# Low halves of the attention weights summed over key chunks by GpSimd ahead of the norm

### What is the reference?

```python
q, k, v, g = xn @ Wq, xn @ Wk, xn @ Wv, xn @ Wg        # 16 query heads, 8 key heads, width 128
log_g = log_sigmoid(GATE_OFFSET + g)
logG = cumsum(log_g, axis=1)
a = (q @ k.T / sqrt(d)) ** 2
a = where(causal, a * exp(logG[:, :, :, None] - logG[:, :, None, :]), 0)
norm = sum(a, axis=-1) + 1e-6
s = ((a @ v) / norm) @ Wc + bc
x = x + s * silu(moe_32_experts(xn))                   # and a second layer: recurrent mixer, 16 experts
```

### What was edited?

For each head GpSimd adds the low halves of a over the key chunks into a new tile a_sum, for the queries 128 to 511 of each query head (for queries 0 to 127 there is only the first chunk). These are seven additions in a head, in its queue behind the second weight split and ahead of the next head's mask. The norm makes the four high products in a row, then one low product for the first 128 columns from a_lo, waits for low_summed, and ends with one low product of 384 columns from a_sum. The low products of a norm take 512 columns where they took 1,280.

```diff
--- before.py
+++ after.py
@@ -232,6 +232,7 @@
         v_hi, v_lo = sb("v_hi", [P, TT, HKV * DH], F32R), sb("v_lo", [P, TT, HKV * DH], F32R)
         qk_hi, qk_lo = sb("qk_hi", [P, REP + 1, T], F32R), sb("qk_lo", [P, REP + 1, T], F32R)
         a_hi, a_lo = sb("a_hi", [P, REP * CAUSAL], F32R), sb("a_lo", [P, REP * CAUSAL], F32R)
+        a_sum = sb("a_sum", [P, REP, T - P], F32R)
         h_hi, h_lo = sb("h_hi", [P, H_SLOTS, T], F32R), sb("h_lo", [P, H_SLOTS, T], F32R)
         y_hi, y_lo = sb("y_hi", [P, Y_SLOTS, T], F32R), sb("y_lo", [P, Y_SLOTS, T], F32R)
         logits0, logits1 = sb("logits0", [P, TT, LOG0]), sb("logits1", [P, TT, E1])
@@ -341,6 +342,7 @@
             "rt_logit rt_score_ready rt_gates rt_turned rt_copied rt_stored0 rt_stored1 rt_steps rt_scaled rt_ln rt_root")
         v_proj, v_hi_ready, v_ready, v_copied, v_ready1 = sems("v_proj v_hi_ready v_ready v_copied v_ready1")
         g_loaded = sem("g_loaded")
+        low_added, low_summed = sems("low_added low_summed")
         (decay_raw, decay_ready, qk_proj, qk_hi_ready, qk_ready, scored, decayed, squared, a_ready,
          summed, weighed, logged, inv_raw, fixed, y_hi_ready, y_ready, out_ready, out_added) = sems(
             "decay_raw decay_ready qk_proj qk_hi_ready qk_ready scored decayed squared a_ready "
@@ -613,8 +615,9 @@
                 for j, (_, width) in enumerate(CHUNKS):
                     at = A_AT[j, q]
                     pe.matmul(norm_ps[:, T - width:T], ones_r[:, :], a_hi[:, at:at + width], start=(j == 0), stop=False)
-                    mm = pe.matmul(norm_ps[:, T - width:T], ones_r[:, :], a_lo[:, at:at + width], start=False, stop=(j == TT - 1))
-                mm.then_inc(summed, 1)
+                pe.matmul(norm_ps[:, 0:P], ones_r[:, :], a_lo[:, A_AT[0, q]:A_AT[0, q] + P], start=False, stop=False)
+                pe.wait_ge(low_summed, i + 1)
+                pe.matmul(norm_ps[:, P:T], ones_r[:, :], a_sum[:, q], start=False, stop=True).then_inc(summed, 1)
 
             def weigh(h, q):
 
@@ -1539,6 +1542,36 @@
                     pool.affine_select(out=there, in_=there, compare_op=ALU.is_ge, fill=0.0, base=0, pattern=[[1, P]],
                                        channel_multiplier=-1).then_inc(decay_ready, 1)
 
+            added = Chain(pool, low_added)
+
+            def low(j, q, first, last):
+
+                at = A_AT[j, q] - j * P
+                return a_lo[:, at + first:at + last].bitcast(F32)
+
+            def sums(q, first, last):
+                return a_sum[:, q, first - P:last - P]
+
+            def low_sum0(h):
+
+                pool.wait_ge(a_ready, h * NSCORE + 2)
+                after(pool, summed, (h - 1) * REP + 1)
+                added(pool.tensor_tensor(sums(0, P, T), low(0, 0, P, T), low(1, 0, P, T), ALU.add))
+                pool.wait_ge(a_ready, h * NSCORE + 3)
+                added(pool.tensor_tensor(sums(0, 2 * P, T), sums(0, 2 * P, T).bitcast(F32), low(2, 0, 2 * P, T), ALU.add))
+                pool.wait_ge(a_ready, h * NSCORE + 4)
+                pool.tensor_tensor(sums(0, 3 * P, T), sums(0, 3 * P, T).bitcast(F32), low(3, 0, 3 * P, T), ALU.add).then_inc(low_summed, 1)
+
+            def low_sum1(h):
+
+                pool.wait_ge(a_ready, h * NSCORE + 5)
+                after(pool, summed, (h - 1) * REP + 2)
+                added(pool.tensor_tensor(sums(1, 2 * P, T), low(0, 1, 2 * P, T), low(2, 1, 2 * P, T), ALU.add))
+                added(pool.tensor_tensor(sums(1, 3 * P, T), sums(1, 3 * P, T).bitcast(F32), low(3, 1, 3 * P, T), ALU.add))
+                pool.wait_ge(a_ready, h * NSCORE + 6)
+                added(pool.tensor_tensor(sums(1, P, 2 * P), low(0, 1, P, 2 * P), low(1, 1, P, 2 * P), ALU.add))
+                pool.tensor_tensor(sums(1, 2 * P, T), sums(1, 2 * P, T).bitcast(F32), low(1, 1, 2 * P, T), ALU.add).then_inc(low_summed, 1)
+
             def log_gates():
 
                 link = Chain(pool, log_steps)
@@ -1596,6 +1629,8 @@
                 step = h * (SLOTS + 1)
                 split_ahead(step)
                 split_ahead(step + 1)
+                low_sum0(h)
+                low_sum1(h)
                 if h + 1 < HKV:
                     mask(h + 1)
                 split_wc(h)
```

### Where does the old version spend its time?

How to read it: one execution, slowest core, us unless ns; L and a number is a source line. 1 busy time by engine, 2 the same in 40 slices (tenths; PEclk the granted TensorE clock), 3 DMA queues, 4 the chain that set the end, 5 groups by cost and what they waited for, 6 DMA issues and landing times.

```text
span 391.8 us, 5107 instructions; the slowest of 8 cores (386.3 to 391.8 us)
## 1 busy us (share of the span) xinstructions
PE 365.3 (93%) x1711; PEld 298.3 (76%) x1711; DVE 258.3 (66%) x468; ACT 210.3 (54%) x386; POOL 177.5 (45%) x212
## 2 busy tenths in 40 slices
PE   5898798999999999999999999998999999999993
PEld 4685676887788787787787787787697777888882
DVE  4378866775766775775775875875669949454434
ACT  3447565564664664664664664653668434545431
POOL 2672449357237418319219219720013437645631
PEclk9689999999999999999999999999999999999999
DMA  5403416708715904704904805711002285778301
GB/s 156 107 3 101 109 55 148 160 2 226 194 23 146 180 10 103 206 1 97 202 12 132 174 5 110 195 46 41 0 2 80 61 214 172 143 194 147 108 2 54
DMA packets 17498, 40.38 MB, mean 103 GB/s; under 512 B 2528, under 2 KB 3264, under 8 KB 17472
## 3 DMA queue, kind: packets, MB, share of 16 engines
q1 hardware_dynamic: 17472, 40.05, 41.8%
HBM read 39.40 MB, written 0.64 MB: 102 GB/s over the span
## 4 chain that ended last, share of the span: by engine, by line
PE 58%; DVE 19%; ACT 10%; DMA 6%; issue 3%; POOL 3%; SPq 1%; DVEq 0%; POOLq 0%; ACTq 0%
PE ring_ps L133 12%; PE ring_ps L135 11%; PE ring_ps L134 11%; PE acc_ps L133 5%; PE acc_ps L134 4%; PE acc_ps L135 4%; DMA scratch<-gates 4%; PE one_ps L616 2%; PE one_ps L615 2%; DMA w_raw<-in_w_v 2%; POOL w_lo L1518 2%; DVE one_ps L1275 1%; DVE qk_lo L1254 1%; PE one_ps L133 1%; ACT scratch L908 1%
## 5 line engine op out<-in xcount | busy, mean ns | idle before, releaser
L1518 POOL TENSOR_TENSOR w_lo<-w_raw,w_hi 128x512 fp32r<-128x512 f32 (+2 forms) x65 | 88.9, 1373 | 45.1 <-ACT w_hi L840 41.7
L133 PE MATMUL ring_ps<-xn_hi,w_hi 128*128 128x512 f32 (+1 forms) x208 | 82.7, 398 | 5.6 <-DVE h_lo L1315 4.6
L134 PE MATMUL ring_ps<-xn_lo,w_hi 128*128 128x512 f32 (+1 forms) x208 | 80.7, 388 | 0.0
L135 PE MATMUL ring_ps<-xn_hi,w_lo 128*128 128x512 f32 (+1 forms) x208 | 80.6, 387 | 0.0
L1539 POOL TENSOR_SCALAR_AFFINE_SELECT scratch<-scratch 128x128 f32<-128x128 f32 x32 | 9.3, 293 | 96.3 <-ACT scratch L891 95.4
L133 PEld LDWEIGHTS ring_ps<-xn_hi,w_hi 128*128 128x128 f32 x208 | 39.4, 189 | 16.4 <-DVE h_lo L1315 7.9
L901 ACT ACTIVATE a_hi<-ring_ps 128x512 fp32r<-128x512 f32 (+2 forms) x48 | 25.2, 526 | 43.5 <-DVE ring_ps L1264 43.5
L135 PEld LDWEIGHTS ring_ps<-xn_hi,w_lo 128*128 128x128 f32 x208 | 39.4, 189 | 8.5
L134 PEld LDWEIGHTS ring_ps<-xn_lo,w_hi 128*128 128x128 f32 x208 | 39.4, 190 | 6.5
L1506 POOL CAST w_hi<-w_raw 128x512 fp32r<-128x512 f32 (+1 forms) x43 | 27.9, 649 | 19.9 <-PE acc_ps L135 8.1
L1264 DVE TENSOR_TENSOR ring_ps<-ring_ps,scratch 128x512 f32<-128x512 f32 (+2 forms) x48 | 27.5, 604 | 11.8 <-PE ring_ps L135 11.8
(11 more groups left out here) (234 smaller groups left out, 851.1 us busy)
## 6 DMA issues: line engine op xcount, KB each, us to landing
scratch<-gates SPq DMA_DIRECT2D x24, 512.0 KB, 6.9
w_raw<-in_w_e SPq DMA_DIRECT2D x34, 256.0 KB, 4.8
w_raw<-in_w_e SPq DMA_DIRECT2D x20, 384.0 KB, 4.6
w_raw<-in_w_qk SPq DMA_DIRECT2D x8, 384.0 KB, 4.2
wc_raw<-in_w_c SPq DMA_DIRECT2D x8, 256.0 KB, 4.0
scratch<-g_rows SPq DMA_DIRECT2D x7, 256.0 KB, 7.4
w_raw<-in_w_v SPq DMA_DIRECT2D x4, 256.0 KB, 4.5
w_raw<-in_w_mix SPq DMA_DIRECT2D x3, 256.0 KB, 6.6
```

What stands on the lines that cost most here:

```text
L133: pe.matmul(out, w_hi, x_hi, start=first, stop=False)
L134: pe.matmul(out, w_hi, x_lo, start=False, stop=False)
L135: return pe.matmul(out, w_lo, x_hi, start=False, stop=last)
L1518: ins = pool.tensor_tensor(w_lo[:, p % W_SLOTS, there], w_raw[:, p % RAW_SLOTS, there], w_hi[:, p % W_SLOTS, there].bitcast(F32), ALU.subt ...
```

### How long did it take before?

| | |
|---|---|
| time, median of 3 | 393.58 us (393.05 to 393.86) |
| profiled execution: its time | 393.52 us |
| profiled execution: span of the slowest core | 391.8 us |
| TensorE busy | 365.3 us (93%) |
| VectorE busy | 258.3 us (66%) |
| ScalarE busy | 210.3 us (54%) |
| GpSimd busy | 177.5 us (45%) |
| GpSimd idle ahead of the mask's lines (L1539) | 96.3 us, of which 95.4 until ScalarE's decay (L891) |

### What happened to the run time?

The kernel now needs 0.99% less time.

The changed kernel took 389.71 us (388.46 to 390.4, 4 runs) against 393.47 us of the kernel before beside it, a ratio of 0.9901 with a 95% interval of 0.9872 to 0.993. Measured a second time on another occasion it took 388.6 us against 394.07 us, a ratio of 0.9874 (0.9846 to 0.9903). It is faster by about 1%: 3.8 us in the first comparison and 5.5 us in the second.

What follows compares the result with a forecast made beforehand. TensorE was taken to bound the kernel between 45 and 266 us. 393.58 - 5.9 (dropped columns) + 0.8 (restarts) + 0.7 (first-head wait) + 0.4 (ring waits) = 389.6 us, range 388.2 to 391.6.

Steps and rivals of the forecast that it cites:

- TensorE bounds the attention, so that a product less is time saved: Between 45 and 266 us TensorE was taken as the bound, its longest class of waits there adding up to 3.3 us.
- 0.37 us for each norm, less 0.05 us for a restart at the new wait: Sixteen norms: 768 dropped columns save 5.9 us in all; a possible restart ahead of each last matmul costs 0.8 us.
- The additions of the second query head end 0.7 us ahead of need: GpSimd's adds end near 145.4; the norm begins near 145.5 and reaches the summed low half some 0.6 us later.
- The way to slower: Adds end over 1.5 us later than reckoned in each head, masks and weight splits pushed, near 396 us; slower 0.06.
- A new wait of 0.7 us in the first head: TensorE waits once in the first head: GpSimd's 1.3 us of adds less 0.6 us of high products.
- 0.4 us for waits that a faster TensorE exposes: Ring waits that a faster TensorE exposes were taken to add 0.4 us to the kernel's time.
- The mask and the weight splits are not pushed: GpSimd's mask begins at 145.47 after 13.49 us idle, so the adds fit and push nothing.

### Why was the prediction right, and which terms were off?

It said 389.6 us for a kernel of 393.6 us, 1.0% faster; 389.71 us was measured beside 393.47 us (ratio 0.9901, 0.9872 to 0.993), and in a second comparison the ratio was 0.9874 (0.9846 to 0.9903). The main cause: TensorE has 768 columns less in each norm while it is the bound, 0.35 us in each of the fourteen norms from the second head on, 4.9 us less some 0.3 us of longer waits for VectorE, and GpSimd's additions stand in a stretch in which it was idle. With the additions made but unread the time was that of the kernel before (0.9989, 0.997 to 1.0009). With the short products and no additions the whole gain was there (0.9879, 0.9854 to 0.9903).

- *TensorE bounds the attention, so that a product less is time saved.* Right from the second head on: a middle head fell from 29.23 us to 28.59 us. Wrong in the first head, 29.40 us before and after on a core that no low clock disturbed. The forecast counted sixteen norms and fourteen paid. The rows that tell it stood in the trace of before: in the first head TensorE waits for VectorE's a_lo (0.5 us) just ahead of the second norm and for qk_lo (0.3 us) behind it, and the gain went into these.
- *0.37 us for each norm, less 0.05 us for a restart at the new wait.* The sum of the two, 0.32 us, was near the 0.35 us measured, but both terms were mis-sized. The 0.37 us was the norm's mean, pauses around its small matmuls and all; the columns alone cost 0.34 us (a matmul of 512 columns starts 0.23 us before its successor, 0.44 to 0.45 ns a column, times 768). The restart was not there: with the short products and no wait for GpSimd the norm took the same 0.92 us to the next product. The 0.05 us was read from the product behind the norm, which took 0.28 us to its successor before (139.14 less 138.86) and takes 0.23 us now, with a matmul of 384 columns ahead of it instead of 128. The 0.05 us has moved to the matmul that now follows the small one: 384 columns take 0.23 us there, with the wait (139.27 less 139.04) and without it (74.78 less 74.55), where they take 0.17 to 0.18 us elsewhere. That fits a pause that belongs to the small matmul ahead and to no wait, though no run changed the order alone.
- *The additions of the second query head end 0.7 us ahead of need.* Right: 0.64 us from the end of the last addition to its reader (145.87 to 146.51). The parts were less exact: 128 and 256 columns took 0.46 and 0.74 us (0.32 and 0.65 were reckoned by columns alone), and the link between them 0.08 us (0.2 was reckoned); the reader, too, came 0.1 us later than reckoned, and the errors cancelled. The room was tested: with additions 1.08 us later TensorE's norm grew by 0.54 us, and the kernel was back at the time before (1.0001, 0.9984 to 1.0017).
- *The way to slower: additions over 1.5 us late, a wait of 0.9 us in each of eight heads beyond the gain, near 396 us.* The 396 us is the forecast's 389.6 us with 0.8 us in eight heads (1.5 us late less 0.7 us of room) on top; a wait of 0.9 us beyond the gain would be near 401 us. The price is borne out by the late additions: 1.08 us cost 0.54 us in each head, as only some 0.6 us of a delay is free, and 1.5 us would cost 0.9 to 1.0 us by this (an estimate). No run was slower than the kernel before.
- *A new wait of 0.7 us in the first head.* The wait is there, 0.4 us, but on most cores it is no cost: the wait for qk_lo behind it (0.3 us before, 0.7 us with short products and no additions) is gone. On one core of eight the first sum came 1.3 us late as well, and there the first head was 1.25 us longer than at the same clock without additions. With the first head left as before, and both kernels on the same chip, no difference showed in the times (388.83 and 388.6 us). By luck the 0.7 us charged here is about what the forecast had counted too much for the first head's two norms.
- *0.4 us for waits that a faster TensorE exposes.* Right in kind and near in size. TensorE's waits for VectorE's h_lo between 40 and 266 us on core 1, 3.3 us before, are 3.5 us now, in the same five places:

```profile
PE ring_ps L133 <- DVE h_lo L1318: 3.5, 5, 0.8
```

So a middle head with such a wait gains 0.64 us and not the 0.70 us of its two norms. The last five heads have one, which makes some 0.3 us.

- *The mask and the weight splits are not pushed.* Right: before, the mask began 1.37 us behind the end of VectorE's last low half (145.47 less 144.10), and with the additions it begins 1.39 us behind (145.84 less 144.45); its second part still waits for ScalarE.

The time fell inside the range because the errors were small and of both signs: too many norms counted and each a little too high, against a restart and a wait that cost nothing. The forecast's terms add up to 4.0 us of gain, and the traces give some 4.6 us (fourteen norms of 0.35 us less 0.3 us), between the 3.8 and 5.5 us of the two comparisons. That the first comparison came within 0.1 us of the forecast is partly luck.

Moving an elementwise addition to GpSimd goes against a rule of thumb. The Trainium skill, "GPSIMD Engine Reference", section "Engine selection", puts elementwise additions on VectorE, as GpSimd takes about twice as long for two inputs. The trace agrees on the ratio: a subtraction of 512 columns takes GpSimd 1.29 us, from SBUF alone, and VectorE 0.69 us, with one operand in PSUM. What decides here is which engine is idle and off the path.

### What carries over to other kernels?

A sum that TensorE makes by a product with ones can be halved by letting an idle engine add the inputs first, and the gain is the columns dropped at TensorE's steady pace, for those stages alone in which TensorE has no wait for another engine around the product. Put the consumer's other work between the last input and the wait, and measure the room: here it was some 0.6 us in each head, and additions 1.08 us later gave the whole gain of 4 to 5 us back. Before charging a new wait, look for the old wait right behind it: the two can be one, as with the 0.4 us here; the 1.3 us on one core, where a stretch of half clock had left no wait behind it, was paid.

### What did the runs show of the hardware that was not expected?

- A wait on a semaphore that has already been reached cost TensorE nothing between two matmuls: 0.92 us for the norm with and without it. Where TensorE really stood still for the sum, the matmul of 384 columns behind the wait took 0.28 us to its successor and not 0.23 us (147.18 less 146.90).
- GpSimd's additions of 128, 256 and 384 columns took 0.46, 0.74 and 1.02 us: some 0.18 us and 2.2 ns a column. A dependent addition follows 0.08 us behind the one before. Short pieces cost more than a long one's price by column says.
- 35 us of GpSimd's additions, all from SBUF, did not lengthen VectorE's instructions with an operand in PSUM (681 and 682 ns, 697 and 698 ns). One instruction of VectorE near the first additions reads two operands from SBUF, the router's product of 128 columns, and that one does depend on GpSimd. In the kernel before it took 0.29 us on core 3, with GpSimd idle, and 1.33 us on core 0, begun 0.1 us behind a subtraction of GpSimd and ended 0.15 us behind its end:

```profile
38.92 0.29 DVE L1215 TENSOR_TENSOR rt_weight<-rt_weight,rt_epick 128x128 f32<-128x128 f32 x1
```

```profile
41.87 1.33 DVE L1215 TENSOR_TENSOR rt_weight<-rt_weight,rt_epick 128x128 f32<-128x128 f32 x1
```

```profile
41.77 1.28 POOL L1518 TENSOR_TENSOR w_lo<-w_raw,w_hi 128x512 fp32r<-128x512 f32 x1
```

With the additions it took 1.31 to 1.33 us on six cores, begun beside a weight split and not beside an addition. On the slowest core of the changed kernel it took 1.90 us beside a split of 768 columns (1.84 us). The Trainium skill, "SBUF — State Buffer", section "SBUF: two separate sides", tells of a port pair that VectorE and GpSimd hold in turn, and names two SBUF inputs of VectorE as a case; both the unchanged instructions with a PSUM operand and this lengthened one agree with that. In no trace here does such an instruction begin during an addition.
